# A routed decoder layer: index in two levels, first FFN tile picked by a product, shorter norms at the end

## The edit

1. At the end of the scan TensorE does the sum of state 61 before the last `weigh`, that of 62 after it, and that of 63 after the first eight transposes.
2. `scale_of` keeps the root and half the variance times the root side by side (`halves`), so that a refinement is two steps instead of three.
3. For the last sequence the gate, the transposes back, the addition and the transposes for the logits go by row tile (`add_late`); part of the logits' correction is done before the products come; ScalarE centres the last two row tiles.
4. The index has two levels: a place is a tile and a lane. VectorE marks the lane (128 columns, `onehot`) and puts the tile's mark on the three columns (`tagged`, 33 columns); one product for each row tile gives the whole index.
5. The rows of the first tile come from a product of the normalized rows with marks of positions 0 to 127 (`first_rows`), turned already; the gather of that tile only serves the residual. Its expert is read before the index is done.
6. GpSimd gathers tiles 1, 0, 2, hands over tile 1 and then gathers the others. TensorE waits for the down weights (`wd_in`) only before the second tile.
7. Filler blocks get shorter, and the one of 16 ahead of the first tile goes.

```diff
@@ carve
-        onehot = [carve(SLOTS * P // 2, dt=F16) for _ in range(TT)]
+        onehot = [carve(P // 2, dt=F16) for _ in range(TT)]
+        first_rows = [carve(P) for _ in range(TT)]
@@ gpsimd
-                link(g.iota(iota16, pattern=[[1, SLOTS * P]], base=0, channel_multiplier=0,
+                link(g.iota(lanes, pattern=[[1, P]], base=-P, channel_multiplier=0,
...
-            for s in range(6):
+            for s in (1, 0, 2):
                 gather(s)
             hand_row(1)
-            gather(6)
-            for s in range(7, SLOTS):
+            for s in range(3, SLOTS):
                 gather(s)
@@ tensor
+            sum_states(STATES * BATCH - 3)
             weigh(BATCH - 1, QUADS - 1)
-            for m in range(STATES * BATCH - 3, STATES * BATCH):
-                sum_states(m)
+            sum_states(STATES * BATCH - 2)
             turns.banks = (0, 1, 2)
             pe.wait_ge(hc_vector, weighed(STATES * BATCH - 1)[1])
-            for step in (1, 5, 2, 6, 3, 7):
+            for step in (1, 5):
                 tail(BATCH - 1, step)
+            sum_states(STATES * BATCH - 1)
+            for step in (2, 6, 3, 7):
+                tail(BATCH - 1, step)
...
             keep_warm(12, 5)
-            turn_back(BATCH - 1)
-            keep_warm(4, 5)
-            pe.wait_ge(taken, turns.count)
-            turn_late(BATCH - 1)
-            keep_warm(4, 5)
+            mixed_at = []
+            for lt in range(2):
+                pe.wait_ge(gated_ready, BATCH + lt)
+                bank = turn()
+                mixed_at.append(turns.count)
+                for k in range(KT):
+                    last = nc.tensor.transpose(ps[:, bank, k * P:(k + 1) * P], gated[:, k, lt * P:(lt + 1) * P],
+                                               identf[:, :])
+                last.then_inc(turned, 1)
+            for lt in range(2):
+                keep_warm(1, 5)
+                pe.wait_ge(taken, mixed_at[lt])
...
+            keep_warm(2, 5)
             route_late(BATCH - 1)
-            keep_warm(14, 7)
+            keep_warm(10, 7)
...
             keep_warm(14, 4)
 
+            pe.wait_ge(x2_ready, TT)
+            for t in range(TT):
+                pe.wait_ge(first_ready, t + 1)
+                for k in range(KT):
+                    last = mm(ps[:, 7, k * P:(k + 1) * P], xres[:, t, k * P:(k + 1) * P], first_rows[t],
+                              start=(t == 0 and k == 0), stop=(t == TT - 1), skip_group_check=True)
+            last.then_inc(xt_pe, 1)
+            pe.wait_ge(expert_ready, 1)
+            first_expert = expert_of(0)
             for t in range(TT):
                 pe.wait_ge(hot_ready, t + 1)
-                for s in range(SLOTS):
-                    last = mm(ps[:, 7, 4 * s:4 * s + 3], onehot[t][:, s * P:(s + 1) * P], tokg[:, t, 0:3],
-                              start=(t == 0 and s == 0), stop=(t == TT - 1), skip_group_check=True)
+                last = mm(ps[:, 4, 0:3 * SLOTS], onehot[t], tagged[:, t, :, :].rearrange("p c s -> p (c s)"),
+                          start=(t == 0), stop=(t == TT - 1))
             last.then_inc(idx_pe, 1)
...
-            keep_warm(16, 4)
-            pe.wait_ge(idx_ready, 1)
-            pe.wait_ge(rows_in[0], 16)
-            turn_rows(rows_s[:, 0, :])
-            pe.wait_ge(w_in, 16 * 20)
-            gate_up(0, expert_of(0))
+            pe.wait_ge(wgu_in, 16 * 16)
+            gate_up(0, first_expert)
             turn_x(1)
-            keep_warm(8, 4)
+            keep_warm(8, 6)
             turn_h(0)
+            pe.wait_ge(wd_in, 16 * 4)
@@ scalar
             put_late(1)
+            act.wait_ge(bias2_ready, 1)
+            for t in range(TT - 2, TT):
+                A(xres[:, t, :], xres[:, t, :], ACT.Identity, bias=nwt[:, t:t + 1],
+                  scale=rstd[:, t:t + 1]).then_inc(x2_ready, 1)
@@ vector, scale_of
-                link(v.tensor_scalar_mul(vb, vb, -0.5))
-                for _ in range(3):
-                    link(v.tensor_tensor(wb, rb, rb, ALU.mult))
-                    link(v.tensor_tensor(wb, wb, vb, ALU.mult))
-                    link(v.scalar_tensor_tensor(out=rb, in0=wb, scalar=1.5, in1=rb, op0=ALU.add, op1=ALU.mult))
...
+                for i in range(3):
+                    link(v.scalar_tensor_tensor(out=wb, in0=halves[:, 0, :], scalar=-1.0, in1=halves[:, 1, :],
+                                                op0=ALU.mult, op1=ALU.mult))
+                    if i < 2:
+                        link(v.scalar_tensor_tensor(out=halves, in0=step, scalar=1.5, in1=halves, op0=ALU.add,
+                                                    op1=ALU.mult))
...
@@ vector, after the scan
-            add_mixed(BATCH - 1)
+            for t in range(TT - 2, TT):
+                add_late(t)
             scale_of(BATCH - 1)
...
-            dve.wait_ge(late_pe, 4)
-            centre(BATCH - 1, x2_ready)
...
             for t in range(TT):
-                v.tensor_scalar(onehot[t], iota16, pos[:, t:t + 1], None, ALU.is_equal).then_inc(hot_ready, 1)
...
+                v.tensor_scalar(first_rows[t], lanes, float(P), pos[:, t:t + 1], ALU.add, ALU.is_equal).then_inc(first_ready, 1)
...
+            link(v.tensor_tensor(reached, pos.rearrange("p (t o) -> p t o", o=1).broadcast_to([P, TT, SLOTS + 1]),
+                                 thr.rearrange("p (o s) -> p o s", o=1).broadcast_to([P, TT, SLOTS + 1]), ALU.is_ge))
+            link(v.tensor_reduce(nreached, reached, axis=AX.X, op=ALU.add))
+            link(v.scalar_tensor_tensor(out=lane, in0=nreached, scalar=-float(P), in1=pos, op0=ALU.mult, op1=ALU.add))
+            link(v.tensor_tensor(in_tile, reached[:, :, 0:SLOTS], reached[:, :, 1:SLOTS + 1], ALU.subtract))
+            link(v.tensor_tensor(tagged, in_tile.rearrange("p t (o s) -> p t o s", o=1).broadcast_to([P, TT, 3, SLOTS]),
+                                 tokg.rearrange("p t (c o) -> p t c o", o=1)[:, :, 0:3, :].broadcast_to([P, TT, 3, SLOTS]),
+                                 ALU.mult))
+            for t in range(TT):
+                v.tensor_scalar(onehot[t], lanes, lane[:, t:t + 1], None, ALU.is_equal).then_inc(hot_ready, 1)
```

More of the change, by code:

```diff
@@ L233, in decoder_layer @@
         gslot = carve(SLOTS)
-        iota16 = carve(SLOTS * P // 2, dt=F16)
+        lanes = carve(P // 2, dt=F16)
+        halves = carve(4, 2, 2)
+        reached = carve(TT * (SLOTS + 1), TT, SLOTS + 1)
+        nreached = carve(TT)
+        lane = carve(TT)
+        in_tile = carve(TT * SLOTS // 2, TT, SLOTS, dt=F16)
+        tagged = carve(TT * 3 * SLOTS // 2, TT, 3, SLOTS, dt=F16)
+        from_e = carve(SLOTS * EXPERTS, SLOTS, EXPERTS)
         assert top[0] <= stacks_top // 2
         top[0] = stacks_top // 2
-        onehot = [carve(SLOTS * P // 2, dt=F16) for _ in range(TT)]
+        onehot = [carve(P // 2, dt=F16) for _ in range(TT)]
+        first_rows = [carve(P) for _ in range(TT)]
         xrow = carve(DM)
@@ L331, in decoder_layer @@
         xt_pe = sem("xt_pe")
-        w_in = sem("w_in")
+        wgu_in = sem("wgu_in")
+        wd_in = sem("wd_in")
         xcur_ready = sem("xcur_ready")
@@ L1606, in gate @@
                 dve.wait_ge(tanh_done, b + 2)
-                v.scalar_tensor_tensor(out=gated, in0=sg, scalar=1.0, in1=gated, op0=ALU.add,
-                                       op1=ALU.mult).then_inc(gated_ready, 1)
+                for lt in range(2):
+                    cols = slice(lt * P, (lt + 1) * P)
+                    v.scalar_tensor_tensor(out=gated[:, :, cols], in0=sg[:, :, cols], scalar=1.0, in1=gated[:, :, cols],
+                                           op0=ALU.add, op1=ALU.mult).then_inc(gated_ready, 1)
             def late_logits(b):
                 raw = ps[:, 4, 16 * (b - BATCH + 2):16 * (b - BATCH + 2) + 2 * EXPERTS].rearrange("p (t e) -> p t e", e=EXPERTS)
-                dve.wait_ge(late_pe, 2 * (b - BATCH + 3))
+                two = (2 * b, 2 * b + 1)
                 if b < BATCH - 1:
+                    dve.wait_ge(late_pe, 2)
                     link(v.tensor_tensor(lg[:, 2 * b:2 * b + 2, :], raw,
@@ L1619, in late_logits, with add_late @@
                     return
-                for t in range(2):
-                    link(v.scalar_tensor_tensor(out=lg[:, 2 * b + t, :], in0=colsum, scalar=nwt[:, 2 * b + t:2 * b + t + 1],
-                                                in1=raw[:, t, :], op0=ALU.mult, op1=ALU.add))
-                for t in range(2):
-                    link(v.scalar_tensor_tensor(out=lg[:, 2 * b + t, :], in0=lg[:, 2 * b + t, :],
-                                                scalar=rstd[:, 2 * b + t:2 * b + t + 1], in1=br_s[:, :], op0=ALU.mult,
-                                                op1=ALU.add))
+                for t in two:
+                    link(v.scalar_tensor_tensor(out=lg[:, t, :], in0=colsum, scalar=nwt[:, t:t + 1], in1=br_s[:, :],
+                                                op0=ALU.mult, op1=ALU.add))
```

(27 more changed lines are left out.)

49 lines of the change are left out of this document (33 added, 16 removed).

## The program it belongs to

```
x = layernorm(x + attn(x))
x = layernorm(x + mixer(ctx) * silu(x))
logits = x @ Wr + br
e, w = argmax(logits), max(softmax(logits))
y = (silu(x @ Wg[e]) * (x @ Wu[e])) @ Wd[e]
x = layernorm(x + y * w)
```

## Baseline

| | us |
|---|---|
| median of 3 runs (lowest, highest) | 485.94 (485.19, 486.09) |
| profiled execution | 486.2 |
| its span, first to last instruction | 484.5 |
| busy: TensorE, VectorE, ScalarE, GpSimd | 427.5, 316.5, 210.1, 224.7 |
| mean granted clock of TensorE | 0.958 of full speed |

### Its profile

One profiled execution on the slowest core, in us unless ns is written; L12 is line 12 of the kernel. 1 busy time (PEld: TensorE's weight loads), 2 busy tenths in 40 slices (PEclk: granted clock), 3 DMA queues, 4 the chain that ended last, 5 costly groups with the idle time before them and its releaser, 6 DMA issues.

```text
span 484.5 us, 8012 instructions
## 1 busy us (share of the span) xinstructions
PE 427.5 (88%) x2643; PEld 215.6 (45%) x2644; DVE 316.5 (65%) x620; ACT 210.1 (43%) x410; POOL 224.7 (46%) x246
## 2 busy tenths in 40 slices
PE   5889698868788998989989999876899999999993
PEld 3445123323234443444434443454446666666652
DVE  3598568999987888868888776588113334433344
ACT  2556446657554556745766458311011222111120
POOL 2000518787786679967799589300541111111001
PEclk9999766999989999999999999989799999999998
DMA  8789939527254282744345320198110000000000
GB/s 234 106 261 96 336 101 113 110 99 99 87 100 100 79 118 88 135 152 197 132 156 147 115 87 1 37 361 254 50 38 11 12 4 8 11 11 11 11 2 8
DMA packets 39366, 49.37 MB, mean 102 GB/s; under 512 B 4664, under 2 KB 32673, under 8 KB 39334
## 3 DMA queue, kind: packets, MB, share of 16 engines
q1 hardware_dynamic: 36322, 46.65, 37.8%
q0 software_dynamic: 1056, 2.10, 1.4%
q10 hardware_dynamic: 1956, 0.21, 0.4%
HBM read 40.72 MB, written 8.91 MB: 102 GB/s over the span
## 4 chain that ended last, share of the span: by engine, by line
PE 61%; DVE 20%; issue 7%; POOL 7%; ACT 2%; DMA 2%; POOLq 0%; SPq 0%; DVEq 0%
PE ps L1144 16%; PE ps L1160 8%; PE ps L870 7%; PE ps L897 5%; DVE arena L1532 5%; PE ps L901 4%; PE ps L943 4%; DVE arena L1465 4%; PE ps L770 3%; DVE arena L1483 3%; POOL arena L641 2%; PE ps L930 2%; PE ps L1152 2%; POOL arena L647 2%; PE ps L783 1%
## 5 line engine op out<-in xcount | busy, mean ns | idle before, releaser
L1336 ACT ACTIVATE arena<-ps 128x512 f32<-128x512 f32 x128 | 76.2, 595 | 90.7 <-PE ps L930 90.5
L1483 DVE TENSOR_REDUCE arena<-ps 128x2 f32<-128x512 f32 x128 | 86.3, 681 | 27.4 <-PE ps L901 23.3
L647 POOL TENSOR_TENSOR arena<-arena 128x512 f32<-128x512 f32 x60 | 76.3, 1272 | 41.6 <-DVE arena L1532 41.5
L641 POOL TENSOR_TENSOR arena<-arena 128x512 f32<-128x512 f32 x64 | 87.1, 1363 | 4.2 <-issue 4.0
L1144 PE MATMUL ps<-arena 128*128 x176 | 77.5, 593 | 0.6 <-ACT arena L1373 0.6
L1532 DVE TENSOR_TENSOR_SCAN arena<-ps,arena 128x512 f32<-128x512 f32 x60 | 72.8, 1214 | 0.5 <-DVE mv L1577 0.2
L870 PE MATMUL ps<-arena,identf 128*128 128x512 f32 x128 | 68.5, 625 | 0.0
L897 PE MATMUL ps<-arena 48*128 48x256 bf16 x256 | 52.1, 285 | 16.3 <-DVE arena L1483 11.0
L1295 ACT ACTIVATE ps<-arena 128x255 f32<-128x255 f32 x128 | 60.4, 473 | 2.4 <-DVEq L1669 2.4
L1769 DVE TENSOR_TENSOR arena<-arena,ps 128x1024 f32<-128x1024 f32 x11 | 13.4, 1220 | 64.9 <-ACT arena L1377 64.9
L717 POOL DMA_INDIRECT out<-rows_s,arena x11 | 10.8, 985 | 88.7 <-DVE rows_s L1798 80.5
(11 more groups left out here) (217 smaller groups left out, 541.3 us busy)
## 6 DMA issues: line engine op xcount, KB each, us to landing
arena<-bc_d SPq DMA_DIRECT2D x32, 512.0 KB, 4.4
arena<-in_L_ffn_Wg SPq DMA_DIRECT2D x8, 512.0 KB, 5.8
arena<-in_L_ffn_Wu SPq DMA_DIRECT2D x8, 512.0 KB, 6.3
arena<-in_L_ffn_Wd SPq DMA_DIRECT2D x4, 1024.0 KB, 12.2
arena<-kp_d SPq DMA_DIRECT2D x8, 384.0 KB, 8.0
arena<-qp_d SPq DMA_DIRECT2D x8, 384.0 KB, 10.2
qp_d<-arena SPq DMA_DIRECT2D x4, 384.0 KB, 8.6
kp_d<-arena SPq DMA_DIRECT2D x4, 384.0 KB, 8.6
```

The lines of the kernel that those rows point to most:

```text
L641: g.tensor_tensor(dBu[m % 3], dtu[:, :, b * SEQ:(b + 1) * SEQ], over_k(bcr[c % BC_RING][:, m % 2, 0, :]), ALU.mult).then_inc(dbu_ready, 1)
L647: g.tensor_tensor(h, h, over_k(bcr[m // 2 % BC_RING][:, m % 2, 1, :]), ALU.mult).then_inc(hc_ready, 1)
L1336: A(prob[2 * (slot % 2) + kt][:, pr * HALF:(pr + 1) * HALF], ps[:, 2 + n % 2, :], ACT.Exp).then_inc(p_ready, 1)
L1483: v.tensor_reduce(negm[b % 2][:, qt, 2 * pair:2 * pair + 2], ps[:, bank, :].rearrange("p (h k) -> p h k", h=2), axis=AX.X, op=ALU.max).the ...
```

## A guess before measuring

Only the chain of waits ahead of the first FFN tile could shrink, the TensorE-bound loop being unedited: 4.1 us to the positions plus 4.7 after, less 0.2 for clock, is 8.6; 486.2 - 8.6 = 477.6 us, range 475.6 to 480.2.

## Measured

New time over old: 0.9826, so faster.

The changed kernel takes 477.5 us, the median of 4 runs (475.96 to 478.1), against 485.81 of the kernel before (4 runs): a ratio of 0.9826, 95% interval 0.9800 to 0.9852. Predicted were 477.6, in a range from 475.6 to 480.2. The profiled execution took 477.8 with a span of 476.0; the one before took 486.2 with 484.5, so the two traces differ by 8.4 to 8.5 us.

The account below looks back on a forecast made before the run.

Parts of the forecast that it names:

- End of the scan: Last state sums reordered around the last weighted sum and the transposes: residual addition 1.4 us earlier, at 314.3.
- Roots: Inverse roots of both norms: ten linked VectorE steps instead of 13, twice three steps saved, 1.2 us.
- Gate and mix: From the gate's second product to the next root, done in halves: 3.50 us instead of 3.82, 0.3 earlier.
- Centring and casts: Last two row tiles' centring to ScalarE, two gate casts behind the marks: positions 1.2 us earlier.
- From the positions to the first tile: VectorE's marks and index instructions take 5.3 us, to 337.1; after activation and copy the first tile starts at 337.9.
- Picking product: TensorE picks the first tile's rows: 32 passes of 0.12, 3.8 us, ending 1.3 us before VectorE's chain.
- Clock: TensorE may fall to half speed in the wait ahead of the counts; first tile 0 to 0.3 later, 0.2 taken.
- 1: First tile runs at 1.2 GHz for 3.2 to 4 us, costing 1.6 to 2: 479.4; chance 0.24.
- 2: Row-picking product sets the end, at its upper bound of 6.9 us: 479.2, or 480.4 starting late; chance 0.08.
- 3: VectorE marks cost what linked instructions cost (0.30 and 0.20), 0.6 us more in each set: 478.9; chance 0.07.
- 4: VectorE marks at their lower bounds, 0.07 each, last mark 1.7 us earlier: 476.0; chance 0.08.
- 5: Without its filler the FFN stays at 1.2 GHz; two full tiles cost 11.4 us: 489.0, slower; chance 0.02.

## Review

### Why the prediction was right

The first tile starts at 338.29, inside the 336.5 to 339.5 that the prediction set itself, and the gain is where it was looked for: of the 8.45 us by which the tile comes earlier, 1.4 are ahead of the residual addition, 1.2 in the roots, 0.5 in gate and mix, 1.0 in centring and casts, and 4.4 behind the positions. That the median came out 0.1 us from 477.6 is luck: the executions of the kernel lie 2.1 us apart, and the errors below partly cancel.

- **End of the scan**: predicted 1.4 us, the trace shows 315.74 - 314.36 = 1.38, and the experiment with the sums back 1.4 (trace) to 1.8. The path inside was wrong, and the sum came out by luck: not two copies and the 0.59 addition (1.43 us) stand between the transposes and the residual addition, but one copy (0.43) and TensorE's output product of 1.14 us (L993), 1.57 together; the other copy and the addition run beside that product.
- **Roots**: 1.2 predicted; from the first root's start to the centring 1.98 us, 2.58 before, twice; 1.17 when undone.
- **Gate and mix**: from the second half of the gate's product to the next root 3.34 us, where 3.82 was before and 3.50 predicted: 0.5, not 0.3. It was not tested by itself.
- **Centring and casts**: 1.2 predicted. From the second root to the positions it was 335.88 - 326.02 = 9.86 and is 331.86 - 323.56 = 8.30; without the root's 0.6 that is 1.0. The centring's share is 0.64 when undone; the casts were not undone by themselves. The errors of this part and of gate and mix cancel: the positions are known at 331.86, predicted 331.8.
- **From the positions to the first tile**: the f32 marks 0.207 each (0.22), the ten others 2.4 (2.5), the f16 marks 0.176 each, where I had 0.12. That is the mis-sized term: taken a tenth of the way from one column to 1408, as if the time grew evenly with the columns. It cost 0.4. From the last mark to the tile it took 0.91, not 0.76, and smaller overestimates made up for that: the last mark ended at 337.38 and the tile began at 338.29, not 337.9.
- **Picking product**: 3.81 us for 32 passes, 0.12 each as chosen, hidden by 1.3 us as worked out. How thin this cover is shows in the kernel without fillers, where it is gone.
- **Clock**: 0.2 was charged and in the profiled run nothing was paid: neither the wait of 2.43 us ahead of the counts nor the narrow products ahead of the tile brought a fall. With the fillers in place even a fall before the counts is free: the execution with the sums back ran at 0.50 from 324 to 330, and its D is still 23.91; without them the fall cost one us. The clock's 0.2, which was not paid, takes back half of the marks' 0.4: 8.45 us for the first tile against 8.6.
- **Loop, gathers, rows**: first gather at 338.80 (338.4), tile 2's rows copied from 353.48 (353.7), no wait in the loop; the late rows did not come. No plain transfer ran any more behind 336.5 (DMA share 0.00 from there to the tile), so the later wait for the down weights gained nothing in this trace.
- **Rivals**: 1 did not come here, but did, at its price, with the marks in one level and with all marks linked. 2 appeared without fillers. 3 is refuted for this kernel and shown to be real when waits are put in: 1.8 us where it said 1.2. 4 is refuted by 0.207 and 0.176 us where it had 0.07. 5 did not come; its price was also misreckoned, since 11.4 us is what one tile in full at the low level costs, not two.

What stays open: why the clock fell with one-level marks and with all marks linked and not with the f32 marks alone linked. Filling one idle stretch did not prevent it, and the stretch behind that one was not filled by itself. Each of these is one trace, and in the executions without a profile the fall may come or not.

### What to carry to other kernels

When a gather leads a chain, the first piece of it can come from a product with marks made on chip, while the gather is prepared; here the kernel with the gather was 3.7 us slower in the trace, about 3.2 of it the gather's own, of a gain of 8.45. Then look at what still stands between that product and its first use: index work that only later tiles need, and a whole copy where half of it would let the next engine start, were worth 2.1 us more in the trace. Judge such edits by the distance between two fixed instructions of one trace, and look at what else stands in that distance (the filler blocks in the kernel with the gather), since whole-program medians here moved by up to a us on their own.

### What the runs showed of the hardware

- A wait between short VectorE instructions has a price: marks of 128 columns start 0.207 (f32) and 0.176 us (f16) apart without it, 0.32 and 0.29 with it.
- The marks in f16 are hardly cheaper than in f32 at 128 columns, while at 1408 columns the f16 mark takes 0.51. Between the two f16 widths that is 0.026 us for each 100 columns, so most of the 0.176 is not the columns.
- 88 index products of 3 columns, paced by the marks, ended 0.47 us behind the last mark, and eight of 33 columns 0.24 us; the first tile followed the last mark by 0.95 and 0.91 us.
- The granted clock can fall a us or two into dense work: with all marks linked and fillers added it was still 1.00 from 340 to 341, in the tile that began at 339.89, and 0.50 from 342 to 344; the tile took 8.84 us in place of 7.14.
- 16 filler blocks of 384 columns took 4.98 us at 0.50, and 14 took 2.44 at 1.00: 0.31 and 0.17 us each. A block put there to keep the clock up can itself become the wait.
